# The second mixture's output matmul: f32 operands against rounded parts in three passes

### What does this kernel compute?

```python
res = x
n = layer_norm(x, g1, be1)
x = res + n + (n @ mix_w + mix_b)
res = x
n = layer_norm(x, g2, be2)
flat = n.reshape(-1, D)                                   # D = 128
probs = softmax(flat @ router_w)                          # E = 8
topw, topi = top_k(probs, 2)
combine = sum(one_hot(topi, E) * topw[..., None], axis=1)
h = silu(einsum('td,edf->tef', flat, w1) + b1)            # F = 512
y = einsum('tef,efd->ted', h, w2) + b2
out = einsum('te,ted->td', combine, y)
return res + out
```

### What does the change do?

In the second mixture alone (`parts=True`):

- The second weights are split once, in quarter 0, by GpSimd: W2h is W2 rounded to float32r, and W2l is the rest.
- In quarters 1 to 3 ScalarE copies each activation tile into a rounded one (hh), and VectorE subtracts it from the whole one (hl).
- In these quarters the output matmul is hh x W2h + hh x W2l + hl x W2h, three rounded passes of 128 columns where before there was one f32 matmul. Quarter 0 keeps the f32 matmul.
- In all four quarters the output matmul is two steps behind the hidden one, with three slots of activations.
- Both halves of an expert are summed in one PSUM bank, and VectorE adds once per expert.

```diff
+        self.lag, self.per = (2, 2) if parts else (1, 1)
...
+    def split_out(self, g, n):
+        mem = self.mem
+        g.tensor_copy(mem.W2h[:, n, :, :], mem.W2[:, n, :, :]).then_inc(self.w2_split, 1)
+        g.wait_ge(self.w2_split, 2 * n + 1)
+        g.tensor_tensor(mem.W2l[:, n, :, :], mem.W2[:, n, :, :], mem.W2h[:, n, :, :].bitcast(F32),
+                        ALU.subtract).then_inc(self.w2_split, 1)
...
-        if k:
-            j, unit = k - 1, (k - 1) % self.UNITS
+        j = k - self.lag
+        if j < 0:
+            return
+        unit, expert, slot = j % self.UNITS, j // self.per, j % (self.lag + 1)
+        if j % self.per == 0:
+            wait(pe, self.acc_done, expert - 1)
+        split = self.parts and j >= self.UNITS
+        if split:
+            pe.wait_ge(self.low_h, j - self.UNITS + 1)
+            pe.wait_ge(self.w2_split, 2 * unit + 2)
+        else:
             pe.wait_ge(self.h_sb, j + 1)
-            wait(pe, self.acc_done, j - 1)
-            for t in range(4):
-                for h in range(2):
-                    last = pe.matmul(self.Y[:, j % 2, t * P:(t + 1) * P], mem.hidden[:, j % 2, h, t * P:(t + 1) * P],
-                                     mem.W2[:, unit, h, :], start=(h == 0), stop=(h == 1))
-            last.then_inc(self.y_mm, 1)
+        for t in range(4):
+            out, cols = self.Y[:, expert % 2, t * P:(t + 1) * P], slice(t * P, (t + 1) * P)
+            for h in range(2):
+                first = j % self.per == 0 and t == 0 and h == 0
+                final = j % self.per == self.per - 1 and t == 3 and h == 1
+                if split:
+                    pe.matmul(out, mem.hh[:, slot, h, cols], mem.W2h[:, unit, h, :], start=first, stop=False)
+                    pe.matmul(out, mem.hh[:, slot, h, cols], mem.W2l[:, unit, h, :], start=False, stop=False)
+                    last = pe.matmul(out, mem.hl[:, slot, h, cols], mem.W2h[:, unit, h, :], start=False, stop=final)
+                else:
+                    last = pe.matmul(out, mem.hidden[:, slot, h, cols], mem.W2[:, unit, h, :], start=first, stop=final)
+        last.then_inc(self.y_mm, 1)
...
     def act_step(self, a, q, n):
         k = q * self.UNITS + n
         a.wait_ge(self.h_mm, k + 1)
-        wait(a, self.y_mm, k - 1)
+        wait(a, self.y_mm, k - self.lag)
+        slot = k % (self.lag + 1)
         for h in range(2):
-            last = a.activation(self.mem.hidden[:, k % 2, h, :], self.H[:, k % 2, h, :], self.func, bias=self.bias_of(n, h))
+            last = a.activation(self.mem.hidden[:, slot, h, :], self.H[:, k % 2, h, :], self.func, bias=self.bias_of(n, h))
         last.then_inc(self.h_sb, 1)
+        if self.parts and q:
+            a.wait_ge(self.h_sb, k + 1)
+            for h in range(2):
+                a.copy(self.mem.hh[:, slot, h, :], self.mem.hidden[:, slot, h, :]).then_inc(self.high_h, 1)
...
     def vector_step(self, v, q, n):
 
         k = q * self.UNITS + n
-        if not k:
+        if self.parts and 1 <= q < self.QUARTERS:
+            mem, i, slot = self.mem, k - self.UNITS, k % (self.lag + 1)
+            wait(v, self.y_mm, k - self.lag)
+            for h in range(2):
+                v.wait_ge(self.high_h, 2 * i + h + 1)
+                last = v.tensor_tensor(mem.hl[:, slot, h, :], mem.hidden[:, slot, h, :], mem.hh[:, slot, h, :].bitcast(F32),
+                                       ALU.subtract)
+            last.then_inc(self.low_h, 1)
+        j = k - self.lag
+        if j < 0 or j % self.per < self.per - 1:
             return
-        j, unit = k - 1, (k - 1) % self.UNITS
-        of, acc = j // self.UNITS, self.quarter(self.acc, j // self.UNITS)
+        of, acc, expert = j // self.UNITS, self.quarter(self.acc, j // self.UNITS), j // self.per
         v.wait_ge(self.y_mm, j + 1)
         v.wait_ge(self.acc_ready, of + 1)
-        wait(v, self.acc_done, j)
-        gate = unit * self.experts // self.UNITS
+        wait(v, self.acc_done, expert)
+        gate = expert % self.experts
         for t in range(4):
-            last = v.scalar_tensor_tensor(out=acc[:, t, :], in0=self.Y[:, j % 2, t * P:(t + 1) * P],
+            last = v.scalar_tensor_tensor(out=acc[:, t, :], in0=self.Y[:, expert % 2, t * P:(t + 1) * P],
...
         for s in range(U):
-            if s == 0:
-                step(eng, Q, 0)
+            if s < self.lag:
+                step(eng, Q, s)
             behind(Q - 1, s)
...
                 if q == 0 and n + 3 < 16:
                     ex.split(g, n + 3)
+                if q == 0:
+                    ex.split_out(g, n)
...
-        expert_buffers(mem, "f", mem.sb("f_hidden", [P, 2, 2, 512]))
+        expert_buffers(mem, "f", mem.sb("f_hidden", [P, 3, 2, 512]))
+        mem.hh, mem.hl = mem.sb("f_hh", [P, 3, 2, 512], F32R), mem.sb("f_hl", [P, 3, 2, 512], F32R)
+        mem.W2h, mem.W2l = mem.sb("f_W2h", [P, 16, 2, P], F32R), mem.sb("f_W2l", [P, 16, 2, P], F32R)
```

More of the change, by code:

```diff
@@ L450, with __init__ @@
     UNITS, QUARTERS = 16, 4
-    def __init__(self, mem, name, experts, top, normalised, bias, b2, router, func, bias_of, acc, into, scaled=None):
+    def __init__(self, mem, name, experts, top, normalised, bias, b2, router, func, bias_of, acc, into, scaled=None, parts=False):
         self.mem, self.ps = mem, mem.ps
@@ L465, in __init__ @@
         self.best_ready, self.route_step, self.route_steps = mem.sem(name + "_best"), mem.sem(name + "_route_step"), 0
-        self.into = into
+        self.into, self.parts = into, parts
+        self.lag, self.per = (2, 2) if parts else (1, 1)
+        if parts:
+            self.high_h, self.low_h, self.w2_split = (mem.sem(name + "_" + s) for s in ("high_h", "low_h", "w2_split"))
     def quarter(self, x, q):
@@ L830, in experts_after_mamba @@
     ex = Experts(mem, "f", 8, 2, False, None, w["b2_1"][:], w["router1"][:], ACT.Silu, bias_of, xm, into,
-                 scaled=(at["g2"], at["be2"]))
+                 scaled=(at["g2"], at["be2"]), parts=True)
     x_added, shifted, mT_mm, mT_sb, mix_mm, mix_sb, more_sb, x_final = (
@@ L933, in behind @@
                 if s == 6:
-                    v.wait_ge(ex.acc_done, 16 * q + 16)
+                    v.wait_ge(ex.acc_done, 8 * q + 8)
                     v.tensor_tensor(tok, tok, ex.quarter(x2, q), ALU.add).then_inc(more_sb, 1)
```

### What does the profiler show before the change?

One profiled execution on the slowest core, in us unless ns is written; L12 is line 12 of the kernel. 1 busy time (PEld: TensorE's weight loads), 2 busy tenths in 40 slices (PEclk: granted clock), 3 DMA queues, 4 the chain that ended last, 5 costly groups with the idle time before them and its releaser, 6 DMA issues. The chain is left out here.

```text
span 1220.7 us, 22542 instructions
## 1 busy us (share of the span) xinstructions
PE 1087.8 (89%) x7970; PEld 924.2 (76%) x7970; DVE 775.0 (63%) x2291; ACT 655.8 (54%) x1294; POOL 440.4 (36%) x484
## 2 busy tenths in 40 slices
PE   4899999993999999983899999999998279999996
PEld 3677777763899999982778878878886269999996
DVE  4677777753265646443688888888887446666544
ACT  3677777770343535432767667667673034454542
POOL 4455555553131510105463563563523234112001
PEclk9899999997899999995999999999998569999999
DMA  3200000003010000001000000000000111000000
GB/s 84 68 2 0 0 0 0 0 2 94 4 42 1 1 1 2 1 1 52 1 1 27 1 1 27 1 2 1 1 2 1 35 52 53 1 10 1 10 1 18
DMA packets 23626, 18.36 MB, mean 15 GB/s; under 512 B 3400, under 2 KB 22384, under 8 KB 23536
## 3 DMA queue, kind: packets, MB, share of 16 engines
q1 hardware_dynamic: 23536, 17.19, 4.9%
HBM read 16.13 MB, written 1.05 MB: 14 GB/s over the span
## 5 line engine op out<-in xcount | busy, mean ns | idle before, releaser
L645 DVE SCALAR_TENSOR_TENSOR tokens_a<-ps,gates,tokens_a 128x128 f32<-128x128 f32 x512 | 144.2, 345 | 214.5 <-PE ps L541 211.8
L438 POOL TENSOR_TENSOR norm<-norm,neg_half 128x4 f32<-128x4 f32 x36 | 36.6, 1016 | 360.3 <-DVE norm L434 360.3
L289 POOL TENSOR_TENSOR probs<-probs,rden 128x1024 f32<-128x1024 f32 x64 | 121.2, 1893 | 119.0 <-DVE rden L264 119.0
L571 ACT ACTIVATE tokens_b<-ps,cols 128x512 f32<-128x512 f32 x128 | 81.0, 683 | 124.8 <-PE ps L533 124.8
L571 ACT ACTIVATE f_hidden<-ps,cols 128x512 f32<-128x512 f32 x128 | 80.9, 683 | 101.5 <-PE ps L533 101.5
L541 PEld LDWEIGHTS ps<-f_W,f_hidden 128*128 128x128 f32 x1024 | 124.3, 192 | 5.2
L541 PEld LDWEIGHTS ps<-e_W,tokens_b 128*128 128x128 f32 x1024 | 124.0, 192 | 5.0
L541 PE MATMUL ps<-f_W,f_hidden 128*128 128x128 f32 x1024 | 124.5, 275 | 0.0
L541 PE MATMUL ps<-e_W,tokens_b 128*128 128x128 f32 x1024 | 124.4, 275 | 0.0
L219 ACT ACTIVATE probs<-ps,nm 128x256 f32<-128x256 f32 x256 | 118.2, 481 | 10.1 <-DVE nm L258 10.1
L258 DVE TENSOR_REDUCE nm<-ps 128x4 f32<-128x1024 f32 x64 | 78.4, 1224 | 33.6 <-PE ps L174 33.6
(11 more groups left out here) (249 smaller groups left out, 2666.8 us busy)
## 6 DMA issues: line engine op xcount, KB each, us to landing
e_W<-in_L_ffn_w_dram SPq DMA_DIRECT2D x32, 128.0 KB, 2.4
f_W<-in_L_ffn_w_dram SPq DMA_DIRECT2D x32, 128.0 KB, 2.3
m_cw<-in_L_attn_conv_w_dram SPq DMA_DIRECT2D x4, 768.0 KB, 4.1
in_all<-in_L_attn_in_w_dram SPq DMA_DIRECT2D x1, 1288.0 KB, 7.0
x_all<-in_L_attn_X_dram SPq DMA_DIRECT2D x4, 256.0 KB, 4.1
out_dram<-x_all SPq DMA_DIRECT2D x4, 256.0 KB, 2.3
probs<-in_L_attn_Wq_dram SPq DMA_DIRECT2D x1, 512.0 KB, 5.4
Wpost<-in_L_attn_Wpost_dram SPq DMA_DIRECT2D x4, 128.0 KB, 5.4
```

Source lines behind the costliest of these rows:

```text
L289: g.tensor_tensor(slot, slot, rden[:, j1 % 4, :].rearrange("p (w o) -> p w o", o=1).broadcast_to([P, W, 256]), ALU.mult).then_inc(s["n_rea ...
L571: last = a.activation(self.mem.hidden[:, k % 2, h, :], self.H[:, k % 2, h, :], self.func, bias=self.bias_of(n, h))
L645: last = v.scalar_tensor_tensor(out=acc[:, t, :], in0=self.Y[:, j % 2, t * P:(t + 1) * P], scalar=self.gates(of)[:, t, gate:gate + 1], in1 ...
```

### How long did it take before?

| | |
|---|---|
| median of three runs | 1224.15 us (1223.99 to 1225.47) |
| the profiled execution | 1222.43 us, its span 1220.7 us, granted TensorE clock 0.949 of full on average |
| TensorE busy | 1087.8 us (89%) |
| VectorE, ScalarE, GpSimd busy | 775.0, 655.8, 440.4 us |
| second mixture, quarter 0, 994 to 1048 us | TensorE 53.82, VectorE 31.25, ScalarE 26.19, GpSimd 17.42 us busy |
| second mixture, quarter 1, 1048 to 1102 us | TensorE 54.00, VectorE 33.80, ScalarE 25.83, GpSimd 8.89 us busy, clock 1.00 |
| second mixture, quarter 3, 1156 to 1210 us | TensorE 54.00, VectorE 22.15, ScalarE 20.89, GpSimd 2.29 us busy, clock 1.00 |

### What was expected?

TensorE was taken to bound the kernel: 24 rounded passes at 0.109 us take 2.62 us against 1.70, 0.92 us more per step, +44 us over 48 steps, and about +1 us at the end. Predicted 1269 us, range 1250 to 1284.

### Faster or slower?

New time over old: 1.0361, so slower.

The changed kernel takes 1267.97 us (median of four runs, 1266.78 to 1268.99) against 1224.07 us (four runs, 1222.8 to 1225.47). The ratio is 1.0361, 95% interval 1.0345 to 1.0376: 43.9 us slower.

The account below looks back on a forecast made before the run.

Parts of the forecast that it names:

- A pass is bound by its weight load, 0.109 us: Output matmul, quarters 1 to 3: a rounded pass costs 0.107 to 0.12 us, likeliest 0.109, its load no quicker than f32.
- 0.92 us more per step, +44 us: TensorE's output matmul: 24 passes take 2.62 us against 1.70, 0.92 us more per step, +44 us over 48 steps.
- The work beside it stays beneath TensorE: Quarter with added subtractions and copies: VectorE and ScalarE each busy some 46 of 69 us; two-step lag holds the chain.
- About +1 us at the end: End of the mixture: the last halves wait for copy and subtraction, about +1 us.
- The other side, 1212 us, if 128 streamed columns bound a pass: Output matmul: 0.06 us a rounded pass, 1.44 us a step, 0.26 less; 1212 us; faster by over 0.2% given 0.14.
- Twice the f32 pass: Output matmul: a rounded pass costs 0.21 us, kernel near 1390 us; held unlikely, no separate chance given.

### Why was the prediction right, and where it missed?

The main cause of the outcome: in quarters 1 to 3 the output matmul of each step has 24 TensorE passes instead of 16, and a rounded pass of 128 columns takes as long as an f32 one, because the load of its 128 stationary columns sets the distance to the next. They last 2.62 us a step instead of 1.70, TensorE is never idle in these quarters, and the kernel goes from 1224.07 to 1267.97 us (1269 was predicted).

- **A pass is bound by its weight load, 0.109 us.** Right. The prediction took the load's price from the router's matmul, whose eight passes over 8 columns start 0.108 us apart. In the changed kernel the passes start 0.11 us apart, and all 24 take 2.62 us, as forecast. The forecast set 0.109 us against 0.106 for an f32 pass, which is 1.70 us over sixteen; from start to start both kinds are 0.11 us apart (f32: 0.112), and each mean is lower because one distance at an end of the row is short. So it is the number of passes that costs, and not their kind. With 64 moving columns instead of 128 they still started 0.111 us apart; with 64 stationary columns and all 128 moving ones they started 0.060 us apart. The Trainium skill says in "TensorE: Matmul & The Clock Gate", section "LDWEIGHTS (loading the stationary operand)", that a load takes about its columns divided by 1.2 in ns, which gives estimates of 107 ns for 128 columns and 53 for 64. The traces agree roughly: the distances, for load and pass together, are 0.111 and 0.060 us, 4% and 13% above.
- **0.92 us more per step, +44 us.** Right in size: the step that was looked at grew from 3.16 to 4.04 us, by 0.88, since the six hidden passes took 1.42 instead of 1.46 us. The mixture grew by 43.0 us and the median by 43.9.
- **The work beside it stays beneath TensorE.** Right for this kernel: 46 us of 69 were forecast for VectorE and for ScalarE, and 46.85 and 45.20 measured. With ScalarE's copies and VectorE's subtractions gone and the 24 passes kept, the kernel took 1266.29 us. But it is right only because the passes are so long. With the f32 matmul back and that work kept the kernel took 1234.95 us, 11 to 12 above the kernel before; TensorE then waited 8.1 us for VectorE's gates and normalised tokens. The gates came late, 2.4 us each of two times, because a subtraction ahead of them on VectorE had waited 2.33 us for ScalarE's copy. The prediction weighed the busy times of a quarter, which do not show this order; the changed kernel has the same 2.3 us on VectorE, and the longer row of passes covers it, in quarter 1 with 0.1 us to spare. With the lag of two steps and the joint sum alone it took 1223.04 us, no different from the kernel before, so these two are free.
- **About +1 us at the end.** Wrong, though small. The prediction let the last halves wait for their copy and subtraction. With a lag of two, the output passes of two earlier halves, 5.2 us of them, still stand between the last hidden passes and those of the last half, and they cover the chain: TensorE waited for nothing at all in the changed quarters. From its last matmul to the end it is 10.5 us in both kernels.
- **The other side, 1212 us, if 128 streamed columns bound a pass.** For this kernel it was wrong: with 64 moving columns the passes stayed 0.111 us apart. The distance of 0.06 us was seen only with half the load, 64 stationary columns. The time was not well priced. At that distance the kernel took 1226.83 us, and TensorE then waited 15.0 us for VectorE. In this order of work the change would have been about even with cheap passes too (one execution), not 12 us faster. Twice the f32 pass, the other extreme, was not seen.

### What carries over to other kernels?

Before an f32 matmul is split into rounded passes, count its weight loads: a pass over few moving columns costs its load (here 0.11 us for 128 stationary columns, with 64 and with 128 moving ones alike), so three passes for two instructions are half as long again. In this kernel's hidden matmul one load serves 512 columns, streamed in 0.23 us, and is hidden beneath them. And work on engines that look idle is free only as long as the bounding step is long: the same copies and subtractions cost nothing beside 4.04 us steps and 11 to 12 us beside 3.16 us ones. What counts is not how full the other engines are (VectorE 41 of 54 us) but what stands ahead of their urgent work: here a subtraction that waited for another engine's copy stood ahead of the next quarter's gates.

### What did the runs show of the hardware?

- A float32r weight load of 128 columns is as long as an f32 one: 192 ns in the records for both, and passes 0.111 against 0.112 us apart from start to start. With 64 columns the record is 135 ns and the distance 0.060 us.
- The granted clock fell while TensorE was never idle. In the run with 64 moving columns a pass, the clock was 0.50, the 1.2 GHz level, in two stretches of 10.24 us, with TensorE busy in all of both and no wait in the 20 us before either. In the slow part a 128-column load and its pass took 0.21 to 0.22 us and a 512-column pass 0.43 us, nearly twice the usual:

```profile
1105.33 0.63 PE L542 MATMUL ps<-f_high,f_W1l 128*128 128x512 f32 x1
1105.76 0.63 PE L543 MATMUL ps<-f_low,f_W1h 128*128 128x512 f32 x1
...
1106.25 0.40 PE L565 MATMUL ps<-f_W2l,f_hh 128*128 128x64 f32 x1
1106.47 0.40 PE L566 MATMUL ps<-f_W2h,f_hl 128*128 128x64 f32 x1
```

That kernel took 1278.61 us, 10.6 more than the changed one, whose three quarters had 1.00 throughout. It was seen in one execution, and what set it off stays open.
- ScalarE loads a table (1.28 us) before the router's exponential and again before the next Silu. In the run with the f32 matmul back these two loads stood ahead of the copy for which VectorE waited 2.33 us.
